# One-core adaLN block: the second norm on the transposes, a reordered drain, and experts in 24 packed groups

## The chip, the cores and the metric

The kernel runs on one core of one Trainium2 chip. The metric is the time of one execution in microseconds on the device; lower is better. The profiled execution is one of them, with its own time.

## What the kernel computes

The input x holds 8 images of 256 tokens with 256 channels, all in fp32. The block has two halves.

```python
mod = silu(c) @ wmod                      # six rows per image: sa, ca, ga, sb, cb, gb
h = layernorm(x) * (1 + ca) + sa
x = x + ga * attention(h)                 # 16 heads of 16, two chunks of 128 tokens, decaying linear attention
h = layernorm(x) * (1 + cb) + sb
x = x + gb * (routed(h) + shared(h))      # 64 experts, hidden size 96, each token picks 6
# routed: an expert keeps the first CAP = 48 tokens that pick it, in token order; the rest are dropped
h1 = silu(buf @ w_gate[e]) * (buf @ w_up[e]);  out = h1 @ w_down[e]     # buf: [48, 256], w_gate: [256, 96]
shared = (silu(h @ ws_gate) * (h @ ws_up)) @ ws_down
```

Attention projects q, k and v with ternary weights, and its output passes two root-mean-square norms before the output projection. The router takes a sigmoid of `h @ gate_w`, chooses 4 of 8 groups of experts and then 6 experts, and scales their weights to a sum of 2.5.

## The kernel before, in words

Each engine has its own program, written out by hand, and they meet at semaphores. Nothing plans the order at run time: on each engine the work runs as its program lists it.

**Image steps.** `token_steps(step, B + 1)` runs steps 0 to 9 on TensorE, ScalarE and VectorE. In step s the attention of image s runs, together with the output projection, the second norm and the logits of image s − 1, and the routing of image s − 2. TensorE's order in a step (L1271) is: `out_stats`, `project_qkv`, `scores` of tile 0, `project_out`, `first_state`, `values` of tile 0, `scores` of tile 1, `shared_down` and `positions` of image s − 2, `invert` of image s − 3, `norm2_transpose`, `values` of tile 1, `logits`, `norm1_transpose` of the next image, `gate_up`. The second norm goes through three engines. VectorE writes z, the normalized rows (L652, called from `norm_apply`). POOL multiplies and adds the modulation rows (L423, L427) and puts the result in `h2row`, which is also what is stored in DRAM for the gathers. TensorE transposes `h2row` (L1219), and ScalarE copies the transposes to `h2T` (L498), which the logits (L1229) and the shared expert's gate and up products (L1239) read. The last two steps, 8 and 9, and what follows them are the drain: no new image comes in, and the routing of the last images is finished.

**Indices.** `slots` (VectorE, L891) gives each pick a row number, 64 rows per expert. `ramps` (ScalarE, L542, 12 activations) and `invert` (TensorE, L1267) turn row numbers into a table of picks, and `indices` (L930) writes `tok_ix`, the token of each row, and `y_ix`, where the result goes.

**Expert phase.** The 64 experts run as 32 pairs of 2 x 64 rows, of which at most 48 each are used. POOL gathers the 128 rows of a pair from DRAM with an indirect DMA (`get`, L471), 14 pairs ahead, and scatters the results with another (`put`, L478), both in one queue: after the first 14 gathers a put and a get take turns. TensorE transposes the rows (L1324) to `xt`, multiplies with gate and up at once (L1335: the 64 rows are the stationary operand, 192 columns of weights move through), transposes the hidden rows (L1342), and multiplies with the down weights (L1348). Two experts lie on two halves of the columns of the array. ScalarE does tanh and two copies for each pair, VectorE one copy and four small operations. fp32 matmuls show as two records each, with a weight load of their own for each; transposes show as one. SP loads the experts' weights four at a time into a ring of nine; seven loads wait for pairs to finish.

**Tail.** When all puts have landed, SP reads all results back (L349) and VectorE, TensorE and ScalarE sum and store them. The change leaves it as it is.

## Time and profile before

| | |
|---|---|
| median of 3 runs | 407.47 us (406.32 to 414.48) |
| profiled execution, its own time | 411.82 us |
| its span | 410.1 us |
| TensorE matmul busy | 308.0 us (75%), 2480 records |
| VectorE busy | 247.3 us (60%) |
| ScalarE busy | 132.9 us (32%) |
| POOL busy | 116.7 us (28%) |
[...]

Busy time is the time in which an engine ran instructions. PE stands for TensorE's matmuls, PEld for its weight loads, which overlap matmuls. [...] In a timeline row the first number is the start from the beginning of the span, the second the length of the group; "x8" is the number of records in it, "128*64 128x192" a stationary operand of 128 rows and 64 columns with 192 columns moving through. What stands in brackets is the idle time ahead of the row and what ended it.

### The profile page before, as it was taken

How to read it: one execution, taken by the hardware profiler on the slowest of the kernel's cores; microseconds unless marked ns; L12 is line 12 of the kernel's file. 1: busy time of each engine (PE TensorE's matmuls, PEld its weight loads, DVE VectorE, ACT ScalarE, POOL GpSimd, SP SyncE). 2: the span in 40 equal slices, each digit the busy share in tenths (PEclk: the TensorE clock that was granted, in tenths of full speed). 3: DMA queues.
4: the chain of work that ended last, by engine and by line, in shares of the span. 5: the costliest groups of instructions: out<-in, count | busy, mean ns of one | idle time of the engine just before them, and what ended most of it. 6: DMA issues, size and time to landing. Idle time of an engine off the chain costs nothing.

```text
span 410.1 us, 7031 instructions
## 1 busy us (share of the span) xinstructions
PE 308.0 (75%) x2480; PEld 225.5 (55%) x2480; DVE 247.3 (60%) x933; ACT 132.9 (32%) x365; POOL 116.7 (28%) x146
## 2 busy tenths in 40 slices
PE   3695994985959969969599682616999899916754
PEld 3572783874847848748488472413555444405543
DVE  3757036676787797777875868643555533304864
ACT  5330230512443615524436151541444422410000
POOL 5210103202220132022300303017777777530000
PEclk9999597996997979969879777656999955776999
DMA  5940699999702324014123000004899994139992
GB/s 177 321 159 10 229 325 215 184 345 223 266 32 76 120 72 154 34 40 153 34 83 110 34 0 32 3 32 112 184 267 252 265 257 119 39 144 417 412 402 85
DMA packets 52707, 65.82 MB, mean 161 GB/s; under 512 B 4446, under 2 KB 47568, under 8 KB 52672
## 3 DMA queue, kind: packets, MB, share of 16 engines
q1 hardware_dynamic: 34224, 42.66, 36.6%
q10 hardware_dynamic: 15376, 15.47, 10.8%
q0 software_dynamic: 3072, 7.25, 7.0%
q8 instruction: 20, 0.33, 0.3%
q14 instruction: 15, 0.12, 0.1%
HBM read 46.03 MB, written 21.53 MB: 165 GB/s over the span
## 4 chain that ended last, share of the span: by engine, by line
PE 35%; issue 25%; DVE 13%; DMA 11%; POOL 10%; ACT 4%; SPq 1%; POOLq 0%; DVEq 0%
DMA egu<-y_dram 7%; PE ps_s L1335 6%; PE ps_o L1211 4%; DMA scm<-h_dram,tok_ix 3%; POOL rstd L413 2%; PE ps_o L1207 2%; PE ps_c L1348 2%; POOL h2row L427 2%; POOL z L423 2%; PE ps_a L1115 2%; PE ps_c L1239 2%; PE ps_o L1348 2%; PE ps_a L1219 2%; PE ps_s L1342 2%; PE ps_b L1324 2%
## 5 line engine op out<-in xcount | busy, mean ns | idle before, releaser
L413 POOL TENSOR_TENSOR rstd<-ve,half_exp 128x2 f32<-128x2 f32 x15 | 11.1, 738 | 152.0 <-DVE ve L646 152.0
L806 DVE TENSOR_TENSOR scm<-ps_s,decay 128x2048 f32<-128x2048 f32 x16 | 36.6, 2286 | 15.2 <-PE ps_s L1190 15.2
L1219 PE MATMUL ps_a<-ident,h2row 128*128 128x128 f32 x32 | 8.9, 434 | 36.2 <-POOL h2row L427 36.2
L1335 PE MATMUL ps_s<-egu,x 128*64 128x192 f32 x256 | 33.4, 389 | 0.0
L542 ACT ACTIVATE h_both<-rise,place 128x128 bf16<-128x128 f32 x96 | 28.9, 402 | 2.0 <-DVE place L911 2.0
L1028 DVE TENSOR_TENSOR egu<-egu 128x1536 f32<-128x1536 f32 x8 | 14.1, 1758 | 21.4 <-DMA egu<-y_dram 21.4
L1361 PE MATMUL ps_a<-egu,ident 128*128 128x256 f32 x48 | 13.4, 436 | 17.9 <-DVE egu L1028 17.9
L1219 PEld LDWEIGHTS ps_a<-ident,h2row 128*128 128x128 f32 x32 | 5.7, 216 | 37.3 <-POOL h2row L427 37.3
L1211 PE MATMUL ps_o<-scm,v_eo 128*32 128x128 f32 x512 | 26.0, 348 | 0.0
L498 ACT ACTIVATE h2T<-ps_a 128x512 f32<-128x512 f32 x8 | 4.8, 597 | 65.0 <-PE ps_a L1219 65.0
L1006 DVE SCALAR_TENSOR_TENSOR z<-z,ps_s 128x96 f32<-128x96 f32 x32 | 8.1, 254 | 26.3 <-ACT z L604 26.2
L1335 PEld LDWEIGHTS ps_s<-egu,x 128*64 128x64 f32 x256 | 18.5, 156 | 7.5 <-issue 2.9
L604 ACT ACTIVATE z<-ps_s 128x96 f32<-128x96 f32 x32 | 8.0, 251 | 43.3 <-PE ps_s L1335 43.3
L1361 PEld LDWEIGHTS ps_a<-egu,ident 128*128 128x128 f32 x48 | 10.2, 220 | 21.1 <-issue 13.6
L1115 PE MATMUL ps_a<-h_both,w_qkv 128*128 128x256 f32 x64 | 19.0, 449 | 3.0 <-ACT h_both L522 3.0
L1173 PE MATMUL ps_c<-w_proj,oT 128*128 128x256 f32 x64 | 15.8, 389 | 4.6 <-ACT v_eo L498 4.0
L1211 PEld LDWEIGHTS ps_o<-scm,v_eo 128*32 128x32 f32 x512 | 16.1, 134 | 5.1 <-issue 3.6
L1190 PE MATMUL ps_s<-qT,k_eo 32*128 32x128 f32 x512 | 18.8, 283 | 0.0
L1190 PEld LDWEIGHTS ps_s<-qT,k_eo 32*128 32x128 f32 x512 | 15.7, 186 | 4.2 <-issue 4.2
L1239 PE MATMUL ps_c<-h2T,ws_gu 128*96 128x256 f32 x64 | 18.0, 431 | 0.0
L1115 PEld LDWEIGHTS ps_a<-h_both,w_qkv 128*128 128x128 f32 x64 | 13.7, 226 | 5.4 <-issue 3.4
L1124 PE MATMUL ps_b<-h_both,w_qkv 128*128 128x256 f32 x64 | 16.2, 398 | 0.0
(241 smaller groups left out, 733.3 us busy)
## 6 DMA issues: line engine op xcount, KB each, us to landing
y_dram<-y_zeros ACTq DMA_DIRECT2D x8, 1536.0 KB, 6.4
egu<-y_dram SPq DMA_DIRECT2D x16, 768.0 KB, 11.0
egu<-in_L_ffn_w_gate SPq DMA_DIRECT2D x16, 384.0 KB, 11.5
egu<-in_L_ffn_w_up SPq DMA_DIRECT2D x16, 384.0 KB, 12.2
ed<-in_L_ffn_w_down SPq DMA_DIRECT2D x16, 384.0 KB, 13.2
mod_b<-mod_dram SPq DMA_DIRECT2D x8, 384.0 KB, 3.9
h_dram<-h2row SPq DMA_DIRECT2D x8, 320.0 KB, 2.3
pre<-in_L_attn_x SPq DMA_DIRECT2D x8, 256.0 KB, 6.2
```

The source lines that it names most:

```text
L413: g.tensor_tensor(out_, in_, half_exp[:, which], ALU.pow).then_inc(S[done], 1)
L542: last = a.activation(ramp[:, n], rise[:], ACT.Relu, bias=place[:, n // TOPK, n % TOPK:n % TOPK + 1])
L806: v.tensor_tensor(scm[:].rearrange("p r j q t -> p (r j q t)"), ps_s[:].rearrange("p r n -> p (r n)"), decay[:].rearrange("p r j q t -> p ...
L1115: last = mm.matmul(ps_a[:, N * j:N * j + N], w_qkv[:, k, P * j:P * j + P], hT[:, k], start=(k == 0), stop=(k == KC - 1))
L1124: last = mm.matmul(ps_b[:, N * j:N * j + N], w_qkv[:, k, C + P * j:C + P * j + P], hT[:, k], start=(k == 0), stop=(k == KC - 1))
L1190: last = mm.matmul(ps_s[:, r, col:col + T], k_eo[q][32 * r:32 * r + 32, j, ts], qT[32 * r:32 * r + 32, j, ts], start=True, stop=True)
L1211: last = mm.matmul(dst[32 * r:32 * r + 32], vq, scm[:, r, j, q], start=(q == 0 and not tile), stop=(q == 1), skip_group_check=True)
L1219: last = mm.transpose(ps_a[:, N * j + T * i:N * j + T * i + T], h2row[b % HBUF][:, i, P * j:P * j + P], ident[:])
L1239: last = mm.matmul(ps_c[0:F, N * g_:N * g_ + N], ws_gu[:, k, g_], h2T[:, k], start=(k == 0), stop=(k == KC - 1))
L1335: last = mm.matmul(e_gups[n][rows].rearrange("p (g f) -> p g f", f=F), xt[n][:, k, rows], egu[:, slot // 2, :, 2 * (slot % 2) + half, k], ...
L1348: last = mm.matmul(e_dn[n][rows, :], e_ht[n][:, rows], ed[:, slot // 2, 2 * (slot % 2) + half], start=True, stop=True)
L1361: last = mm.matmul(ysum[b % 2][:, C * i:C * i + C], ident[:], y[:, i, j], start=(j == 0), stop=(j == 2))
```

## The change

The second norm. TensorE transposes z itself as soon as VectorE has written it. ScalarE, which copied the transposes, now applies scale and bias in two activations (`norm2_out`), from columns of the modulation that 16 small matmuls in step 0 produce (`norm2_columns`); SP waits for these before it loads expert weights over the matrix that they read. POOL still makes `h2row` for the store. The logits move ahead of the values of tile 1, `shared_down` moves from before `positions` to behind those values, and `project_out` writes another bank (`ps_a`) with a wait on k_lam instead of one on v.

The drain. `token_steps` runs steps 0 to 7 only, and the rest is written out: the order of the last two images' work on TensorE, ScalarE and VectorE is new, the shared part's outputs of images 6 and 7 come after the indices, VectorE makes 5 of the last 12 ramps, and three banks are used in place of one.

The expert phase. An expert has 48 rows instead of 64, without gaps, so that 128 rows gathered together (a group) belong to 3 or 4 experts: 24 groups, 8 blocks of 8 experts and 3 groups. Gate and up now have the weights (96 columns) as the stationary operand and an expert's 48 columns of `xt` moving through, once for gate and once for up; the result is already transposed, and the transposes of the hidden rows and their copies are gone. tanh and the two products run once for a block, on 384 columns. The down product takes 32 rows at a time, on four strips of the array, and a second time for the strips in which two experts meet. Gathers and scatters number 24 each.

```diff
-SLOTS = 64
-SHIFT = 56
+SLOTS = 48
+SHIFT = 64
 ROWS = E * SLOTS
 KEYS = C + E
...
+GROUPS = ROWS // P
+BLOCKS = E // 8
+PER = GROUPS // BLOCKS
+WIDE = PER * P
...
+        own = sb("own", [P, PER, 8])
+        w_one = sb("w_one", [P, 2, 8])
+        xt = [mod_b[i][:].rearrange("p a c -> p (a c)").rearrange("p (k r) -> p k r", k=KC) for i in range(NBUF)]
+        gate_buf = w_qkv[:].rearrange("p k c -> p (k c)")
+        e_exp = [gate_buf[0:F, WIDE * i:WIDE * i + WIDE] for i in range(NBUF)]
+        e_h = [gate_buf[0:F, WIDE * (NBUF + i):WIDE * (NBUF + i) + WIDE] for i in range(NBUF)]
...
+        e_gate = [ps_s[0:F, 2 * i, 0:WIDE] for i in range(NBUF)]
+        e_up = [ps_s[0:F, 2 * i + 1, 0:WIDE] for i in range(NBUF)]
...
+            sp.wait_ge(S["m_mm"], 4)
...
-            for k in range(PAIRS // 2 - QUADS):
-                sp.wait_ge(S["dnp"], 2 * k + 2)
+            for k in range(E // 4 - QUADS):
+                sp.wait_ge(S["dnp"], PER * (k // 2) + 2 + k % 2)
                 load_quad(QUADS + k, k)
...
-                g.tensor_tensor(z2[:], z2[:], spread(mod_b[b % 2][:, 2], 1, NT), ALU.mult).then_inc(S["h2_mul"], 1)
+                seen(pool, S[f"st_h{b % HBUF}"], 16 * (b // HBUF))
+                rows = h2row[b % HBUF][:, :, 0:C]
+                g.tensor_tensor(rows, z2[:], spread(mod_b[b % 2][:, 2], 1, NT), ALU.mult).then_inc(S["h2_mul"], 1)
                 pool.wait_ge(S["h2_mul"], b + 1)
-                seen(pool, S["h2t_done"], b - 1)
-                seen(pool, S[f"st_h{b % HBUF}"], 16 * (b // HBUF))
-                g.tensor_tensor(h2row[b % HBUF][:, :, 0:C], z2[:], spread(mod_b[b % 2][:, 1], 1, NT),
-                                ALU.add).then_inc(S["h2_ready"], 1)
+                g.tensor_tensor(rows, rows, spread(mod_b[b % 2][:, 1], 1, NT), ALU.add).then_inc(S["h2_ready"], 1)
...
+            def norm2_out(b):
+
+                act.wait_ge(S["h2t_done"], b + 1)
+                act.wait_ge(S["m_cols"], 2)
+                for j in range(KC):
+                    last = a.activation(h2T[:, j], ps_a[:, N * j:N * j + N], ACT.Identity,
+                                        scale=mod_cols[:, 6 + j, b:b + 1], bias=mod_cols[:, 4 + j, b:b + 1])
+                last.then_inc(S["h2T_ready"], 1)
...
+            token_steps(step, B - 1)
+            ramps(B - 3, NT * TOPK)
+            tanh_shared(B - 2)
+            norm2_out(B - 1)
+            exponentials(B - 1)
+            gates(B - 2)
+            ramps(B - 2, NT * TOPK)
+            tanh_shared(B - 1)
+            gates(B - 1)
+            ramps(B - 1, RAMPS)
+
+            def weigh(q):
+                act.wait_ge(S["dnp"], q + 1)
+                act.wait_ge(S["wcol_ready"], q + 1)
+                seen(act, S[f"st_put{q % OBUF // 2}"], 32 * (q // OBUF))
+                copy(e_out[q % OBUF], e_dn[q % NBUF], wcol[q % WBUF][:, 0:1]).then_inc(S["e_evac"], 1)
+
+            def block_step(k):
+                if k >= 1:
+                    for q in range(PER * (k - 1), PER * k - 1):
+                        weigh(q)
+                if k < BLOCKS:
+                    act.wait_ge(S["gup"], k + 1)
+                    seen(act, S["gh_ready"], k - 1)
+                    a.activation(e_exp[k % NBUF], e_gate[k % NBUF], ACT.Tanh, scale=0.5).then_inc(S["ge_exp"], 1)
+                if k >= 1:
+                    weigh(PER * k - 1)
+
+            block_steps(block_step)
 
             for b in range(B):
...
+            token_steps(step, B - 1)
+            par, hb = (B - 1) % 2, (B - 1) // 2
+            router_scores(B - 2)
+            out_norms(B - 1, par)
+            shared_out(B - 3, par)
+            residual(B - 1, par, hb)
+            shared(B - 2)
+            seen(dve, S["h2_mul"], B - 1)
+            seen(dve, S["h2t_done"], B - 1)
+            norm_apply(B - 1, [x2[par][:, i] for i in range(NT)], mv2, rstd2, z2, "ln2", "z2_ready")
+            router_choice(B - 2)
+            router_scores(B - 1)
+            add_picks(B - 3)
+            slots(B - 2)
+            router_choice(B - 1)
+            add_picks(B - 2)
+            slots(B - 1)
+            last_ramps()
             add_picks(B - 1)
             indices()
-
-            def pair_step(q):
-                if not at_end(q, PAIRS - 1):
-
...
+            def take_rows(q):
+                m, x, w = q % PER, q % XBUF, q % WBUF
+                dve.wait_ge(S["xtp"], q + 1)
+                seen(dve, S["gup"], q // PER - 1)
+                v.tensor_copy(xt[q // PER % NBUF][:, :, P * m:P * m + P], e_xt[q % NBUF].rearrange("p (k r) -> p k r", k=KC)
+                              ).then_inc(S["xt_taken"], 1)
+                v.tensor_tensor(w_one[:, q % 2], xr[x][:, C + 8 * (q // PER):C + 8 * (q // PER) + 8], own[:, m],
+                                ALU.mult).then_inc(S["w_part"], 1)
+
+            def take_weights(q):
+                dve.wait_ge(S["w_part"], q + 1)
+                seen(dve, S["e_evac"], q + 1 - WBUF)
+                v.tensor_reduce(wcol[q % WBUF], w_one[:, q % 2], AX_X, ALU.add).then_inc(S["wcol_ready"], 1)
...
+            def block_step(k):
+                if k == 0:
+                    for q in range(PER):
+                        take_rows(q)
+                        take_weights(q)
+                else:
+                    n = (k - 1) % NBUF
+                    dve.wait_ge(S["ge_exp"], k)
+                    v.scalar_tensor_tensor(out=e_exp[n], in0=e_exp[n], scalar=1.0, in1=e_gate[n],
                                            op0=ALU.add, op1=ALU.mult).then_inc(S["silu_step"], 1)
-                    dve.wait_ge(S["silu_step"], q + 1)
-                    v.scalar_tensor_tensor(out=e_h[n], in0=e_gu[n], scalar=0.5, in1=e_gups[n][:, F:2 * F],
+                    dve.wait_ge(S["silu_step"], k)
+                    seen(dve, S["dnp"], PER * (k - 2))
...
             def project_out(b):
-                seen(pe, S["sh_ready"], b)
-                seen(pe, S["v_taken"], min(b + 2, B) if isinstance(b, int) else b + 2)
+                pe.wait_ge(S["rr_a"], min(b + 2, B))
+                pe.wait_ge(S["klam_ready"], min(b + 2, B))
                 for i in range(NT):
                     for k in range(KC):
-                        last = mm.matmul(ps_c[:, C * i:C * i + C], oT[:, i, k], w_proj[:, k],
+                        last = mm.matmul(ps_a[:, C * i:C * i + C], oT[:, i, k], w_proj[:, k],
                                         start=(k == 0), stop=(k == KC - 1))
...
             def norm2_transpose(b):
-                pe.wait_ge(S["h2_ready"], b + 1)
+                pe.wait_ge(S["z2_ready"], b + 1)
                 for j in range(KC):
                     for i in range(NT):
-                        last = mm.transpose(ps_a[:, N * j + T * i:N * j + T * i + T], h2row[b % HBUF][:, i, P * j:P * j + P],
-                                           ident[:])
+                        last = mm.transpose(ps_a[:, N * j + T * i:N * j + T * i + T], z2[:, i, P * j:P * j + P], ident[:])
...
                     scores(s, 1)
                 if has_two:
-                    shared_down(s - 2)
                     positions(s - 2)
                 if s >= 3:
                     invert(s - 3)
+                if before(s, 1):
+                    norm2_columns()
                 if has_prev:
                     norm2_transpose(s - 1)
+                if has_prev:
+                    logits(s - 1)
                 if cur:
                     values(s, 1)
-                if has_prev:
-                    logits(s - 1)
+                if has_two:
+                    shared_down(s - 2)
                 if nxt:
                     norm1_transpose(s + 1)
-                if has_prev:
+                if has_prev and s < B - 1:
                     gate_up(s - 1)
 
-            token_steps(step, B + 1)
-
+            token_steps(step, B - 1)
+
+            out_stats(B - 1)
+            project_out(B - 1)
+            gate_up(B - 2)
+            norm2_transpose(B - 1)
+            logits(B - 1)
+            positions(B - 2)
+            invert(B - 3)
+            gate_up(B - 1)
+            positions(B - 1)
+            invert(B - 2)
+            pe.wait_ge(S["hot_ready"], B + 1)
             invert(B - 1)
             pe.wait_ge(S["picks_added"], B)
             pe.wait_ge(S["c_const"], 14)
-            pe.wait_ge(S["f5"], B)
-            mm.matmul(ps_o[:, 0:2 * PAIRS], unramp[:], picks[:], start=True, stop=True).then_inc(S["unramped"], 1)
+            pe.wait_ge(S["lg_exp"], B)
+            mm.matmul(ps_b[:, 0:2 * GROUPS], unramp[:], picks[:], start=True, stop=True).then_inc(S["unramped"], 1)
+            for b in range(B - 2, B):
+                shared_down(b)
 
             pe.wait_ge(S["pre_ready"], B)
             pe.wait_ge(S["slots_ready"], B)
 
-            def pair_step(q):
...
+            def gate_up_of(e):
+                n, col, slot = e // 8 % NBUF, SLOTS * (e % 8), e // 4 % QUADS
+                if e % 8 == 0:
+                    pe.wait_ge(S["xt_taken"], PER * (e // 8 + 1))
+                    seen(pe, S["gh_ready"], e // 8 + 1 - NBUF)
+                if e % 4 == 0:
+                    pe.wait_ge(S[f"ld_quad{slot}"], 48 * (e // 4 // QUADS + 1))
+                for half, ps in enumerate((e_gate[n], e_up[n])):
                     for k in range(KC):
-                        last = mm.transpose(e_xt[n][:, P * k:P * k + P], xr[x][:, k:C:KC], ident[:])
-                    last.then_inc(S["xtp"], 1)
-                if not before(q, 0) and not at_end(q, PAIRS):
-                    n, slot = q % NBUF, q % RING
-                    pe.wait_ge(S["xt_taken"], q + 1)
-
-                    if slot % 2 == 0:
-                        pe.wait_ge(S[f"ld_quad{slot // 2}"], 48 * (q // RING + 1))
-                    for half in range(2):
-                        rows = slice(SLOTS * half, SLOTS * half + SLOTS)
-                        for k in range(KC):
-                            last = mm.matmul(e_gups[n][rows].rearrange("p (g f) -> p g f", f=F), xt[n][:, k, rows],
-                                             egu[:, slot // 2, :, 2 * (slot % 2) + half, k],
-                                             start=(k == 0), stop=(k == KC - 1))
+                        last = mm.matmul(ps[:, col:col + SLOTS], egu[:, slot, half, e % 4, k], xt[n][:, k, col:col + SLOTS],
+                                        start=(k == 0), stop=(k == KC - 1))
+                if e % 8 == 7:
                     last.then_inc(S["gup"], 1)
-                if not before(q, 1) and not at_end(q, PAIRS + 1):
-                    n = (q - 1) % NBUF
-                    pe.wait_ge(S["gh_ready"], q)
-                    mm.transpose(e_hts[n], e_h[n], ident[:]).then_inc(S["htp"], 1)
-                if not before(q, 2):
-                    n, slot = q % NBUF, (q - 2) % RING
-                    pe.wait_ge(S["ht_taken"], q - 1)
-                    for half in range(2):
-                        rows = slice(SLOTS * half, SLOTS * half + SLOTS)
-                        last = mm.matmul(e_dn[n][rows, :], e_ht[n][:, rows], ed[:, slot // 2, 2 * (slot % 2) + half], start=True, stop=True)
-                    last.then_inc(S["dnp"], 1)
-
-            pair_steps(pair_step)
-
-            pe.wait_ge(S["e_evac"], PAIRS)
-            pe.wait_ge(S["xt_taken"], PAIRS)
+
+            def rows_out(q):
+
+                n, h = q % NBUF, e_h[q // PER % NBUF]
+                if q % PER == 0:
+                    pe.wait_ge(S["gh_ready"], q // PER + 1)
+                seen(pe, S["e_evac"], q + 1 - NBUF)
+                first, second = [], []
+                for t in range(4):
+                    at = P * q + 32 * t
+                    ea, eb = at // SLOTS, (at + 31) // SLOTS
+                    first.append((t, eb, 32))
+                    if ea != eb:
+                        second.append((t, ea, SLOTS * eb - at))
+                for t, e, rows in first + second:
+                    col = P * (q % PER) + 32 * t
+                    last = mm.matmul(e_dn[n][32 * t:32 * t + rows], h[:, col:col + rows], ed[:, e // 4 % QUADS, e % 4],
+                                    start=True, stop=True)
+                last.then_inc(S["dnp"], 1)
+
+            def block_step(k):
+                if k == 0:
+                    for q in range(PER):
+                        rows_in(q)
+                for e in range(8):
+                    if k < BLOCKS:
+                        gate_up_of(8 * k + e)
+                    if k + 1 < BLOCKS and e in (0, 3, 6):
+                        rows_in(PER * (k + 1) + e // 3)
+                    if k >= 1 and e in (2, 5, 7):
+                        rows_out(PER * (k - 1) + e // 3)
+
+            block_steps(block_step)
```

## Rows read from the trace of the kernel before

**Rows 1.** Busy time by stage: window, us, busy us (records) by engine, clock, DMA.
```profile
45.00:237.00 192.00, 157.28 (x1576) 130.15 (x1574) 134.74 (x534) 73.12 (x188) 36.45 (x40) 0.86 0.51 139
...
275.00:360.00 85.00, 77.55 (x480) 39.66 (x480) 36.69 (x162) 30.82 (x96) 62.45 (x63) 0.80 0.74 181
```

**Rows 2.** Timeline of an image step: start, us, engine, line, operation, [idle <-releaser].
```profile
167.84 1.97 PE L1173 MATMUL ps_c<-w_proj,oT 128*128 128x256 f32 x8 [0.59 <-ACT v_eo L498]
...
177.96 1.11 PE L1219 MATMUL ps_a<-ident,h2row 128*128 128x128 f32 x4 [4.06 <-POOL h2row L427]
...
179.43 1.08 PE L1211 MATMUL ps_o<-scm,v_eo 128*32 128x128 f32 x16
...
174.48 0.73 DVE L652 TENSOR_SCALAR z<-x,mv,rstd 128x256 f32<-128x256 f32 x2 [0.33 <-POOL rstd L413]
...
183.90 1.02 ACT L522 ACTIVATE h_both<-ps_a,mod_cols 128x256 f32<-128x256 f32 x2 [0.17 <-PE ps_a L1093]
```

**Rows 3.** Timeline of the drain, VectorE and ScalarE.
```profile
228.93 0.73 DVE L652 TENSOR_SCALAR z<-x,mv,rstd 128x256 f32<-128x256 f32 x2 [0.88 <-POOL rstd L413]
...
274.77 0.18 DVE L943 CAST tok_ix<-tok_f 128x32 uint32<-128x32 f32 x1
...
267.79 3.61 ACT L542 ACTIVATE h_both<-rise,place 128x128 bf16<-128x128 f32 x12 [2.00 <-DVE place L911]
```

**Rows 4.** Timeline of the expert phase, TensorE and POOL.
```profile
281.97 1.55 PE L1335 MATMUL ps_s<-egu,x 128*64 128x192 f32 x8
...
328.33 0.51 PE L1324 MATMUL ps_b<-ident,scm 128*128 128x128 f32 x2 [1.59 <-DMA scm<-h_dram,tok_ix]
...
334.81 0.70 PE L1324 MATMUL ps_b<-ident,decay 128*128 128x128 f32 x2
335.44 1.56 PE L1335 MATMUL ps_s<-egu,x 128*64 128x192 f32 x8
...
337.31 1.12 PE L1348 MATMUL ps_c<-ed,s_h 96*64 96x256 f32 x4
338.36 0.70 PE L1324 MATMUL ps_a<-ident,decay 128*128 128x128 f32 x2
...
359.30 0.60 PE L1348 MATMUL ps_o<-ed,s_h 96*64 96x256 f32 x4
...
315.74 1.02 POOL L478 DMA_INDIRECT y_dram<-h_both,y_ix  x1 [0.31 <-issue]
317.06 1.03 POOL L471 DMA_INDIRECT scm<-h_dram,tok_ix  x1 [0.30 <-ACT oT L498]
...
362.34 0.99 POOL L478 DMA_INDIRECT y_dram<-osq,y_ix  x1 [0.30 <-issue]
```

**Rows 5.** Busy time and granted clock in six windows.
```profile
45.80:49.30 3.50, 3.50 (x13) 3.14 (x14) 0.16 (x1) 1.28 (x3) 0.69 (x1) 0.50 0.36 119
49.40:52.70 3.30, 3.30 (x9) 2.58 (x9) 0.00 (x0) 0.60 (x1) 0.72 (x1) 0.50 1.03 275
...
275.00:281.00 6.00, 0.68 (x2) 0.32 (x2) 0.81 (x5) 0.00 (x0) 4.36 (x5) 0.50 0.28 70
...
175.70:182.40 6.70, 4.44 (x41) 3.16 (x42) 5.57 (x15) 0.68 (x2) 2.13 (x2) 0.50 0.20 59
...
288.00:328.00 40.00, 38.74 (x283) 21.13 (x280) 21.57 (x95) 18.48 (x57) 30.84 (x31) 1.00 1.03 244
329.50:353.00 23.50, 23.50 (x101) 10.08 (x97) 7.55 (x34) 6.86 (x21) 17.68 (x18) 0.50 0.63 161
```

**Rows 6.** Weight loads: two timeline rows, two lines' durations (ns min/median/max).
```profile
162.51 0.95 PE L1133 MATMUL ps_a<-stat_w,h_both 128*128 128x1 f32 x8
...
236.63 1.97 PE L1229 MATMUL ps_b<-gate_sb,h2T 128*128 128x64 f32 x8
...
L1133 PEld LDWEIGHTS ps_a<-stat_w,h_both x64: 190/192/192, 24.1 to 217.7; 128*128 128x128 f32 x64
...
L1239 PEld LDWEIGHTS ps_c<-h2T,ws_gu x64: 163/163/283, 74.4 to 259.6; 128*96 128x96 f32 x64
```

More of the change, by code:

```diff
@@ L267, in token_steps, with block_steps @@
                 step(t, t % 2, t // 2, max(t - 1, 0) // 2)
-        def pair_steps(step):
-            for q in range(-1, PAIRS + 2):
-                step(q)
+        def block_steps(step):
+            for k in range(BLOCKS + 1):
+                step(k)
         def before(v, start):
@@ L436, in unramp_table @@
                                     base=-i, channel_multiplier=-1).then_inc(S["c_const"], 1)
+                g.affine_select(out=own[:], in_=own[:], pattern=[[-P, PER], [SLOTS, 8]], compare_op=ALU.is_ge, fill=0.0,
+                                base=SLOTS - 1, channel_multiplier=-1).then_inc(S["c_const"], 1)
             def step(s):
@@ L484, in _ @@
             pool.wait_ge(S["st_fill"], 16 * B)
-            for q in range(PAIRS):
+            for q in range(GROUPS):
                 put(q)
-                if AHEAD + q < PAIRS:
+                if AHEAD + q < GROUPS:
                     get(AHEAD + q)
@@ L534, in gates, with ramps @@
                 last.then_inc(S["w_ready"], 1)
-            def ramps(b):
+            def ramps(b, upto):
                 act.wait_ge(S["slots_ready"], b + 1)
+                act.wait_ge(S["c_half"], 2)
                 seen(act, S["v_done"], min(b + 4, B))
                 seen(act, S["inv_done"], b)
-                for n in range(NT * TOPK):
+                for n in range(upto):
                     last = a.activation(ramp[:, n], rise[:], ACT.Relu, bias=place[:, n // TOPK, n % TOPK:n % TOPK + 1])
@@ L570, in step @@
                 if s >= 3:
-                    ramps(s - 3)
+                    ramps(s - 3, NT * TOPK)
                 if s >= 2:
@@ L574, in step @@
                 if has_prev:
-                    act.wait_ge(S["h2t_done"], s)
-                    copy(h2T[:].rearrange("p j t -> p (j t)"), ps_a[:]).then_inc(S["h2T_ready"], 1)
+                    norm2_out(s - 1)
+                if has_prev:
+                    exponentials(s - 1)
                 if cur:
@@ L992, in _ @@
+            router_choice(B - 2)
[6 more added lines that the diff above has]
+            last_ramps()
             add_picks(B - 1)
             indices()
-            def pair_step(q):
-                if not at_end(q, PAIRS - 1):
-                    n = (q + 1) % NBUF
-                    dve.wait_ge(S["xtp"], q + 2)
-                    seen(dve, S["gup"], q)
-                    v.tensor_copy(xt[n].rearrange("p k r -> p (k r)"), e_xt[n]).then_inc(S["xt_taken"], 1)
-                if not before(q, 0) and not at_end(q, PAIRS):
-                    n = q % NBUF
-                    dve.wait_ge(S["ge_exp"], q + 1)
-                    v.scalar_tensor_tensor(out=e_gu[n], in0=e_exp[n], scalar=1.0, in1=e_gups[n][:, 0:F],
+            shared(B - 1)
@@ L1021, in _ @@
-            pair_steps(pair_step)
+                if k + 1 < BLOCKS:
+                    for q in range(PER * (k + 1), PER * (k + 2)):
+                        take_rows(q)
+                        take_weights(q)
+            dve.wait_ge(S["c_const"], 15)
+            block_steps(block_step)
             def half_sums(b):
@@ L1083, in gate_rows, with norm2_columns @@
                 last.then_inc(S["m_mm"], 1)
+            def norm2_columns():
+                pe.wait_ge(S["state_ready"], 1)
+                for i in range(4):
+                    for k in range(KC):
+                        last = mm.matmul(ps_b[:, B * i:B * i + B], wmod_sb[:, k, 3 * C + P * i:3 * C + P * i + P], c_cols[:, k],
+                                        start=(k == 0), stop=(k == KC - 1))
+                last.then_inc(S["m_mm"], 1)
             def norm1_transpose(b):
```

206 lines of the change are left out of this document (109 added, 97 removed).

## The prediction

> **What bounds the kernel now.** I read the page first, for the stages and the uneven clock. The busy table by stage comes next [rows 1]: image steps to 237 us, a drain to 275, the expert phase to 360, then a tail that the change doesn't touch. TensorE is busy 157.3 of 192.0 us in the image steps and 77.6 of 85.0 in the expert phase. The timeline of one image step shows where it waits [rows 2], that of the drain the chain to the gather indices [rows 3], that of the expert phase the cost of a pair and of POOL's indirect DMAs [rows 4]. The windows [rows 5] put the granted clock beside busy time.
>
> In an image step TensorE waits 4.06 us for POOL's second norm row, and 0.59 us for the copies of v ahead of the output projection [rows 2]. The expert phase has two limits of nearly one size. POOL needs 1.33 us from one indirect DMA to the next [rows 4]; 64 of them make 85 us. TensorE needs 2.12 us for a pair at 2.4 GHz (283 records in 40.0 us, 15 a pair) [rows 5] and 3.55 us at 1.2 GHz (334.81 to 338.36) [rows 4].
>
> **Image steps.** The z rows of two images two steps apart begin at 174.48 and 228.93: a step is 27.2 us [rows 2, 3]. The projection now writes ps_a and waits for k_lam instead of v: −0.59. From z (ends 175.21) to the values of tile 1 it is 3.7 us now (2.75 for POOL's multiply and add, 0.9 for the transposes) [rows 2]. After, it is 0.9 of transposes, 1.0 for ScalarE's two scaled copies instead of one (the pair at 183.90 has their shape) [rows 2], and the logits, which move ahead of the values: 8 records at 0.10 to 0.21 us [rows 6], say 1.3; with handovers 3.4, so −0.3. Behind the values the logits go and the shared down projection comes, each about a microsecond: −0.1. POOL's two passes stay, beside other work; the router's tail on VectorE comes forward, where it waited. ScalarE's wait for the transposes holds up the exponential and the copy of the outputs, both of which come after it anyway. Seven steps at −1.0: **−7**. Ends: 0, and −23 if the clock no longer falls, since 6.7 us a step run at 1.2 GHz (0.50 from 175.7 to 182.4) [rows 5]. I take −7, as TensorE still waits twice in that stretch (2.5 us before the transposes, 1.1 for ScalarE) and its row there is the nearest. The 16 extra matmuls of the first step (16 x 0.10 to 0.21, 1.7 to 3.4 us once) lie in front of a mask that VectorE has not reached; cover gone, they cost that. SP's new wait for them puts off the first weight loads, which nobody reads before 282 [rows 4].
>
> **Drain.** From the z of image 6 (228.93) to tok_ix (274.77) it is 45.8 us now [rows 3]. I laid the new order out with the same durations: POOL's 2.7 us leaves the path of the last image, the shared part's outputs (two passes of VectorE each) go behind the index chain, and of the last 12 ramps (3.61 us) [rows 3] ScalarE does 7 (2.1 us) beside VectorE's 5. Against this the last projection and gate products stay in series. Sum 41: **−5**, ends −9 and 0.
>
> **Expert phase, per block of 8 experts.** Gate and up exchange operands. Now 64 rows are the weights and 192 columns move; 4 matmuls a pair. After, 96 weight columns are loaded for each 48 moving columns, 4 matmuls an expert: 32 a block, 64 records. The trace has no such shape. Eight records with 128 weight columns take 0.95 us at 2.4 GHz with 1 moving column, 1.97 us at 1.2 GHz with 64 [rows 6]. That is 0.12 and 0.25 each with the last one's latency in it, 0.10 and 0.21 apart without; as one column or 64 makes so little difference, the load sets them. A load of 96 columns is shorter (163 against 190 ns) [rows 6]; by columns it is 0.16 at 1.2 GHz, 0.08 at 2.4. Ends at 1.2 GHz: 0.09 (only moving columns count: 8 records of 192 take some 1.5 us on two strips at once [rows 4], so one of 48 takes 1.5/8 x 2/4) and 0.21 (as 128). I take 0.16, since both rows are bound by loads.
> At 1.2 GHz a block is: 64 x 0.16 = 10.2; three sets of transposes at 0.63 [rows 4] = 1.9; three groups of rows out. There 2 records in a row on one strip of the array take 1.05 (337.31 to 338.36) [rows 4]; four strips run at once, as in the values (16 records in 1.0) [rows 2], and then one or two strips that hold a second expert run again: 1.9 a group, 5.7. Switches between kinds of product, an estimate at 0.2 each from the 3.55 us of a pair that hold some 2.8 of streaming, add 1.2. Block: **19.0 us**. The first has no rows out (12.9); after the last come tanh, two products and three groups (7.7). Sum 12.9 + 7 x 19.0 + 7.7 = 154.
> At 2.4 GHz: 5.4 + 1.3 + 3.0 + 0.2 = 9.9 a block, 81 in all.
> Start: the first gate product comes at 281.97, 7.0 after tok_ix [rows 3, 4]; after, it needs three gathers, so 8.9. Now the last product begins at 359.30 and the last put at 362.34, three behind, since POOL is late [rows 4]; with 48 DMAs (64 us) POOL waits for TensorE and the tail starts 2 us sooner behind it. From tok_ix to the end of products: 84.6 now, 8.9 + 154 = 163 after: +78, −2: **+76**. VectorE and ScalarE had 36.7 and 30.8 us in this stage [rows 1] and lose work; TensorE covers them. SP's weight loads wait for rows out of the blocks before, four blocks ahead.
>
> **Which clock.** The phase starts at 1.2 GHz: TensorE idles before it and has 0.50 from 275 to 281 [rows 5]. Being busy does not bring 2.4 GHz by itself: from 329.5 to 353.0 TensorE was busy 23.50 of 23.50 us on pairs and had 0.50 throughout; from 45.8 to 49.3, busy all the time with one-column products and then the first of long ones, it had 0.50, and the rise came only after 49.4 to 52.7, in which nothing but 256-column products ran [rows 5]. A packed block has no such stretch; its matmuls are shorter than any pair's. So nearest is the row that stayed low, and I take 1.2 GHz for the whole phase.
> [...]
>
> **Sum.** The profiled execution took 411.82 us for a span of 410.1, 4.3 over the median of 407.47 (runs 406.32 to 414.48). −7 −5 +76 = +64 on it is 476; on the median, **471 us**. Its own range: the block 17 to 21 (−14, +14), clock of the image steps, drain: 448 to 486.
>
> **Rivals.**
> 1. The clock rises in the first block and stays. For it: pairs kept 1.00 for 40 us [rows 5]. Against: it has to rise first. 90 instead of 163 us behind tok_ix, so +5.6 −2: −8, **399 us**, 388 to 410. It decides if a block takes under some 11 us. Not slower. Chance 0.22, half of it faster by 2%.
> 2. The clock is high in part of the phase, after a stretch where rows out lie dense, and falls at a wait for a gather, as it did after the one before 328.33 in this trace [rows 4]: four blocks of each, 76 − 4 x 9.1 = +40, **435 us**. Chance 0.08.
> 3. Weight loads hide behind other work, and POOL stays the limit with 48 DMAs: 64 us in place of 85. −12 −21: **374 us**. For it, TensorE loads beside products; against it, the one-column rows [rows 6]. Chance 0.10.
> 4. The forecast, 1.2 GHz throughout: 0.60.
>
> **Numbers.** Slower by over 2% (415.6): 0.60 + 0.08 = 0.68. Faster (399.3): 0.11 + 0.10 = 0.21. Within 2%, about what a measurement of this kernel can tell from no change: 0.11. 471 is the likeliest case's. The range must take in most of the first rival to leave no more than 2 in 10 out: 390 to 484.
>
> **What would show it.** The granted clock from the first gate product to the last rows out: 0.50 throughout, against 1.00 for rival 1. The time from one block to the next: 19, or 9.9. The distance of gate records: 0.16, or 0.08; half of either is rival 3, with POOL without gaps. tok_ix some 12 us sooner; z 26.2 us apart; transposes of the second norm 0.1 us behind z. The forecast is wrong by its largest term if the clock rises, by the next if four strips don't run at once.

## The result and the profile after

The changed kernel takes **464.7 us** (median of 10 runs, 462.40 to 467.38), the kernel before 408.92 beside it (10 runs, 406.32 to 414.48): ratio 1.1375 (95% interval 1.1338 to 1.1413), slower by 56 us. All ratios are of fast runs, so that they can differ a little from the quotient of the medians: a few runs of the kernel before were slower at a lower granted clock, such as 417.94 us at 0.815 beside 405.91 at 0.846. The profiled execution took 464.36 us for a span of 462.6; before it was 411.82 and 410.1. The mean granted clock fell from 0.838 to 0.731. It is a share of full speed: 1.00 and 0.50 are the values that last for long in these traces, and a window that holds both has one between (0.52 from 281.50 to 285.00 before). The profiles give no frequency; where the forecast and the expectations write 2.4 and 1.2 GHz, the traces have 1.00 and 0.50.

The windows say where it went. Columns as in [rows 1]; the boundaries follow the stages of this kernel.
```profile
45.00:231.00 186.00, 162.08 (x1536) 133.20 (x1534) 129.09 (x520) 74.85 (x193) 34.90 (x39) 0.86 0.50 145
231.00:263.00 32.00, 20.91 (x124) 15.97 (x124) 23.98 (x136) 13.27 (x40) 5.76 (x6) 0.66 0.04 13
...
270.00:422.00 152.00, 140.87 (x820) 105.98 (x820) 27.67 (x93) 15.28 (x32) 48.71 (x48) 0.50 0.35 101
```
The third row is the packed phase: TensorE is busy 140.87 of 152.00 us, 93%, and its granted clock is 0.50 throughout. In the pairs of before it had 1.00 for 40 us [rows 5].

Two timelines give the chain of stages (start, us, engine, line, operation, idle before with its releaser): VectorE's z of image 6 and the gather indices,
```profile
229.48 0.73 DVE L691 TENSOR_SCALAR z<-x,mv,rstd 128x256 f32<-128x256 f32 x2 [0.91 <-POOL rstd L425]
...
268.94 0.18 DVE L1002 CAST tok_ix<-tok_f 128x24 uint32<-128x24 f32 x1
```
and TensorE's rows of the packed phase.
```profile
277.47 1.52 PE L1456 MATMUL ps_s<-mod_b,egu 128*96 128x48 f32 x8 [0.52 <-DVE mod_b L1081]
...
329.94 1.52 PE L1456 MATMUL ps_s<-mod_b,egu 128*96 128x48 f32 x8
331.26 0.65 PE L1444 MATMUL ps_b<-ident,h2row 128*128 128x128 f32 x2
331.70 2.69 PE L1456 MATMUL ps_s<-mod_b,egu 128*96 128x48 f32 x16
334.32 1.94 PE L1476 MATMUL ps_o<-ed,w_qkv 96*32 96x256 f32 x12
336.19 1.52 PE L1456 MATMUL ps_s<-mod_b,egu 128*96 128x48 f32 x8
...
351.76 1.94 PE L1476 MATMUL ps_c<-ed,w_qkv 96*32 96x256 f32 x12
...
409.74 1.08 PE L1476 MATMUL ps_o<-ed,w_qkv 96*32 96x256 f32 x8
...
412.24 1.92 PE L1476 MATMUL ps_o<-ed,w_qkv 96*32 96x256 f32 x10
```
L1456 is the gate and up products, L1444 the transposes of a group of rows in, L1476 rows out. Only one rows out in a block has 12 records, so from one such row to the next (334.32 to 351.76) is one block: 17.44 us. Eight gate records take 1.32 to the start of the next row (329.94 to 331.26), which is 0.16 each.

Against [rows 3, 4] the span of 462.6 less 410.1, +52.5, splits so: z of image 6 at 229.48 against 228.93, +0.55; from there to tok_ix 39.46 against 45.84, −6.4; from tok_ix to the start of the last products 143.3 (268.94 to 412.24) against 84.5, **+58.8**; from there to the last put 3.27 (its row is below) against 3.04, +0.2; the tail 47.1 against 47.8, −0.7.

One image step, TensorE (L1321 the transposes of the second norm, L1330 the logits, L1351 the shared down projection):
```profile
147.05 0.66 PE L1321 MATMUL ps_a<-ident,z 128*128 128x128 f32 x4 [2.21 <-DVE z L691]
148.82 1.78 PE L1330 MATMUL ps_b<-gate_sb,h2T 128*128 128x64 f32 x8 [1.11 <-ACT h2T L580]
150.39 0.74 PE L1309 MATMUL ps_o<-q_lam,state 128*128 128x128 f32 x2
...
153.81 2.08 PE L1351 MATMUL ps_b<-ws_d,s_h 96*128 96x256 f32 x4
155.68 0.70 PE L1192 MATMUL ps_a<-ident,z 128*128 128x128 f32 x4
156.22 1.89 PE L1342 MATMUL ps_c<-h2T,ws_gu 128*96 128x256 f32 x8
...
166.97 1.99 PE L1275 MATMUL ps_a<-w_proj,oT 128*128 128x256 f32 x8
...
174.47 0.65 PE L1321 MATMUL ps_a<-ident,z 128*128 128x128 f32 x4 [2.21 <-DVE z L691]
```
The wait of 4.06 us [rows 2] has become two, of 2.21 and 1.11. A step still takes 27.42 (147.05 to 174.47), against 27.2 before. The windows of two of its stretches:
```profile
149.00:155.60 6.60, 6.60 (x48) 4.94 (x49) 5.12 (x32) 1.36 (x3) 0.70 (x1) 0.50 0.19 62
...
156.30:174.40 18.10, 15.82 (x177) 13.50 (x175) 13.52 (x56) 9.79 (x27) 2.91 (x4) 1.00 0.30 107
```
Most of the logits, the values and the shared down projection run at 0.50, the rest of the step at 1.00. The steps are not all alike: three take 27.42, but from 174.47 it is 29.08 to the next, as the low clock lasts through gate and up there (3.16 us instead of 1.89):
```profile
184.05 3.16 PE L1342 MATMUL ps_c<-h2T,ws_gu 128*96 128x256 f32 x8
...
203.55 1.05 PE L1321 MATMUL ps_a<-ident,z 128*128 128x128 f32 x4 [2.20 <-DVE z L691]
```
And POOL at the end of the phase:
```profile
412.93 0.98 POOL L493 DMA_INDIRECT y_dram<-k_eo,y_ix  x1 [0.82 <-ACT k_eo L513]
414.22 0.98 POOL L493 DMA_INDIRECT y_dram<-h_both,y_ix  x1 [0.30 <-issue]
415.51 0.98 POOL L493 DMA_INDIRECT y_dram<-h_both,y_ix  x1 [0.30 <-issue]
```

### The profile page after: what moved, and what is told of

The parts are those of the page before. It is cut to its first block, busy times and chain, and to the rows that moved or that the text cites. A ratio compares the mean times of both kernels' runs of the same rounds, so it can differ in the third digit from the quotient of the medians.

```text
span 462.6 us, 7608 instructions
## 1 busy us (share of the span) xinstructions
PE 384.0 (83%) x2832; PEld 301.2 (65%) x2832; DVE 236.3 (51%) x870; ACT 118.2 (26%) x304; POOL 101.1 (22%) x133
## 4 chain that ended last, share of the span: by engine, by line
PE 56%; issue 21%; DVE 9%; DMA 6%; ACT 4%; POOL 3%; SPq 0%; POOLq 0%; DVEq 0%
PE ps_s L1456 18%; PE ps_c L1476 5%; PE ps_o L1476 4%; PE ps_a L1214 4%; DMA egu<-y_dram 4%; PE ps_o L1313 3%; PE ps_b L1330 3%; PE ps_c L1342 3%; PE ps_o L1309 2%; PE ps_b L1351 2%; PE ps_o L1266 2%; DVE egu L1118 1%; POOL rstd L425 1%; PE ps_a L1321 1%; PE ps_b L1502 1%
## 5 line engine op out<-in xcount | busy, mean ns | idle before, releaser
L1456 PEld LDWEIGHTS ps_s<-mod_b,egu 128*96 128x96 f32 x512 | 87.2, 279 | 17.6 <-issue 16.7
L1456 PE MATMUL ps_s<-mod_b,egu 128*96 128x48 f32 x512 | 89.6, 359 | 0.5 <-DVE mod_b L1081 0.5
L1081 DVE COPY mod_b<-ps_b 128x256 f32<-128x256 f32 x12 | 5.1, 425 | 45.1 <-PE ps_b L1444 45.1
L1081 DVE COPY mod_b<-ps_a 128x256 f32<-128x256 f32 x12 | 5.1, 425 | 42.5 <-PE ps_a L1444 42.4
L1476 PE MATMUL ps_c<-ed,w_qkv 96*32 96x256 f32 (+1 forms) x128 | 23.1, 635 | 0.0
L1476 PE MATMUL ps_o<-ed,w_qkv 96*32 96x256 f32 (+1 forms) x128 | 23.1, 635 | 0.0
L1502 PEld LDWEIGHTS ps_a<-egu,ident 128*128 128x128 f32 x48 | 10.5, 225 | 18.9 <-issue 13.0
L1330 PE MATMUL ps_b<-gate_sb,h2T 128*128 128x64 f32 x64 | 14.3, 398 | 8.9 <-ACT h2T L580 8.9
L1321 PE MATMUL ps_a<-ident,z 128*128 128x128 f32 x32 | 5.7, 303 | 18.8 <-DVE z L691 18.8
L1330 PEld LDWEIGHTS ps_b<-gate_sb,h2T 128*128 128x128 f32 x64 | 12.8, 296 | 11.0 <-ACT h2T L580 11.0
L1275 PE MATMUL ps_a<-w_proj,oT 128*128 128x256 f32 x64 | 17.7, 424 | 0.0
```

The lines of the kernel that those rows point to most:

```text
L1275: last = mm.matmul(ps_a[:, C * i:C * i + C], oT[:, i, k], w_proj[:, k], start=(k == 0), stop=(k == KC - 1))
L1330: last = mm.matmul(ps_b[:, E * i:E * i + E], h2T[:, k, T * i:T * i + T], gate_sb[:, k], start=(k == 0), stop=(k == KC - 1))
L1456: last = mm.matmul(ps[:, col:col + SLOTS], egu[:, slot, half, e % 4, k], xt[n][:, k, col:col + SLOTS], start=(k == 0), stop=(k == KC - 1))
L1476: last = mm.matmul(e_dn[n][32 * t:32 * t + rows], h[:, col:col + rows], ed[:, e // 4 % QUADS, e % 4], start=True, stop=True)
L1502: last = mm.matmul(ysum[b % 2][:, C * i:C * i + C], ident[:], y[:, i, j], start=(j == 0), stop=(j == 2))
```

## The experiments

My theory: the packed phase runs at 0.50 because nothing in it raises the clock, and there a block costs by its weight loads. The rivals were that the packed phase is slow in itself, that the low clock comes from how the changed drain ends, that only TensorE's idle time counts for the clock, and that the moving columns set the distance of the gate records.

**Each half alone.** The first kernel has the image steps and drain of the change and the 32 pairs of before with their 64 slots; the second the reverse.

> The changed image steps and drain, with the 32 pairs of before as the expert phase. Theory: the parts add up. The z rows of image 6 came 0.55 us later after the change (229.48 against 228.93), the drain behind them took 39.5 us instead of 45.8, and the pairs take what they took (84.6 us from the indices to the last product): about 402 us, 6 under before, ratio 0.985. Rival, the parts are coupled through the clock: other gaps bring other stretches at 1.2 GHz among the pairs, and the time lies anywhere from 396 to 412.

> The packed expert phase behind the image steps and drain of before. Theory: the whole slowdown is the expert phase, +58.8 us between the indices and the last product, and the start of the phase is at 1.2 GHz here too: 467 us, granted clock 0.50 throughout the blocks, 17.4 us a block. Rival, the low clock comes from how the changed drain ends: the blocks run at 2.4 GHz here and the time is 400 to 415.

Image steps alone: 403.44 us (401.44 to 404.42), ratio 0.9878, interval 0.9815 to 0.9942. Packed alone: 468.93 (468.43 to 470.38), ratio 1.1477, 1.1401 to 1.1553. By these ratios, on 409.9 us of the kernel before beside them, that is −5.0 and +60.5, together the +56 of the whole within their intervals. In the first, tok_ix came at 267.98 (274.77 before), and z of image 6 at 230.23: the gain is the drain's, not the steps'. In the second, the granted clock was 0.50 from 265.0 to 435.7, so the low clock does not need the changed drain.

**The same phase at a granted clock of 1.00.** Four long products, whose result nobody reads, are put ahead of the first rows in, where TensorE waits for the gathers, and one behind each of the first three.
```diff
+            def fill(n, ps):
+                for _ in range(n):
+                    mm.matmul(ps, ident[:], w_proj[:, 0], start=True, stop=True)
...
                 if k == 0:
+                    fill(4, ps_c[:, C:2 * C])
                     for q in range(PER):
                         rows_in(q)
+                        fill(1 if q < PER - 1 else 1, ps_c[:, C:2 * C])
```

> The changed kernel with 7 extra matmuls of 256 moving columns into an unused half bank: 4 before the first rows are transposed, then one behind each of the first three groups. Theory: a block is slow because it runs at 1.2 GHz and because nothing in it lifts the clock; once lifted it may hold. Then a block takes 9 to 10 us and the time is 400 to 412. If it is lifted and falls again, the time is between that and 465, by how long it held. Rival, the cost is in the shapes and not in the clock: 465 to 467 whatever the clock.

It took **408.06 us** (405.60 to 408.50), ratio 0.9964, 0.9934 to 0.9994: 56.6 us back for seven matmuls. Windows of TensorE about the fillers (columns as above), and the phase behind them:
```profile
271.00:274.70 3.70, 2.07 (x4) 1.17 (x4) 2.79 (x5) 0.00 (x0) 3.09 (x3) 0.50 0.32 78
274.80:278.40 3.60, 3.60 (x9) 2.82 (x10) 0.00 (x0) 0.00 (x0) 2.75 (x3) 0.52 0.48 120
...
278.40:360.00 81.60, 77.03 (x823) 60.56 (x821) 24.38 (x88) 15.27 (x32) 42.62 (x43) 1.00 0.66 165
```
Its timeline (L1443 the fillers, L1449, L1461, L1481 rows in, gate and up, rows out):
```profile
274.79 3.69 PE L1443 MATMUL ps_c<-w_proj,ident 128*128 128x256 f32 x8 [1.51 <-DVE pre L940]
...
280.54 0.88 PE L1461 MATMUL ps_s<-mod_b,egu 128*96 128x48 f32 x8
...
292.60 1.07 PE L1481 MATMUL ps_o<-ed,w_qkv 96*32 96x256 f32 x12
...
297.33 1.48 PE L1461 MATMUL ps_s<-mod_b,egu 128*96 128x48 f32 x16
...
302.15 1.07 PE L1481 MATMUL ps_c<-ed,w_qkv 96*32 96x256 f32 x12
```
The clock rises at the end of 3.69 us in which TensorE ran nothing but the 256-column fillers and then stays at 1.00 over the very blocks that could not raise it: a block takes 9.55 us (292.60 to 302.15), and 16 gate records 1.48 instead of 2.69. So the packed phase is slow by its clock.

**The same time filled with short products.** At the same places fourteen products of one column each, about as long in time.
```diff
-                for _ in range(n):
-                    mm.matmul(ps, ident[:], w_proj[:, 0], start=True, stop=True)
+                for _ in range(4 * n // 2):
+                    mm.matmul(ps[:, 0:1], ident[:], w_proj[:, 0, 0:1], start=True, stop=True)
```

> The same places filled with 14 matmuls of one moving column behind 128 weight columns, which keep TensorE busy equally long at 1.2 GHz (0.43 us each against 0.85). Theory: what went before each rise in the traces were long products, and loads do not lift the clock: it stays 0.50, and the time is 465 to 467. Rival, busy time lifts it: same result as with the long filler.

One run: 468.08 us, 1 over the upper end of what was expected. TensorE's first fillers and the window of the phase:
```profile
273.70 3.58 PE L1443 MATMUL ps_c<-w_proj,ident 128*128 128x1 f32 x16 [1.51 <-DVE pre L940]
```
```profile
278.40:360.00 81.60, 81.60 (x485) 65.78 (x488) 15.79 (x61) 7.16 (x15) 27.40 (x28) 0.50 0.49 137
```
The wait ahead of them is the same 1.51 us, they fill 3.58 us instead of 3.69, and afterwards TensorE is busy 81.60 of 81.60 us at 0.50. In this pair of kernels, what raised the clock is not that the gap was filled but what filled it.

**Fillers in every wait.** If the clock also eats the image steps' gain, holding it should bring that back. The changed kernel gets four long products between `attn_ready` and the transposes of the second norm, two ahead of the logits' wait for h2T, five ahead of the wait for `pre_ready` and one behind each of the first three rows in. A kernel with the pairs of before and the changed image steps gets the same in its steps and eight at the start of the pairs; the kernel before gets eight in its 4 us wait and eight at the start of the pairs.
```diff
-                pe.wait_ge(S["h2T_ready"], b + 1)
...
+                for _ in range(2):
+                    mm.matmul(ps_b[:, C:2 * C], ident[:], w_proj[:, 0], start=True, stop=True)
+                pe.wait_ge(S["h2T_ready"], b + 1)
...
+                    pe.wait_ge(S["attn_ready"], s)
+                    for _ in range(4):
+                        mm.matmul(ps_a[:, 0:C], ident[:], w_proj[:, 0], start=True, stop=True)
                     norm2_transpose(s - 1)
```

> The changed kernel with extra long matmuls in three places: 4 in the wait for z ahead of the transposes of the second norm and 2 in the wait for ScalarE ahead of the logits, in each image step, and 5 + 3 ahead of and between the first groups of the expert phase. Theory: the change gained nothing in the image steps (z of image 6 at 229.48 against 228.93) since the logits and the shared down projection now run at 1.2 GHz behind the waits. With the clock held at 2.4 GHz a step takes about 24 us instead of 27.4, z of image 6 comes near 207, and the time is 382 to 390 (408.1 with the filler of the expert phase alone). Rival, the step is bound elsewhere (VectorE's order): steps of 26 to 27.4 and 400 to 408, whatever the clock.

> The kernel before with the same treatment: 8 long matmuls in the 4 us wait for the second norm's row of each image step, 8 ahead of the first gathered rows. Theory: 4.4 of the 6.7 us at 1.2 GHz in a step are busy, so a step loses 2.2 us: seven steps, 15 us; the expert phase stays bound by POOL. 390 to 396 against 409. Rival, the filler delays as much as it gains: 405 to 412.

> The changed image steps and drain with the pairs of before (403.4 us without filler), and the same filler in both waits of the image steps and 8 ahead of the first rows. Theory: -21 to -23 in the image steps as in the run with everything filled, the expert phase stays at the 85 us of 64 indirect DMAs: 379 to 386. Against the all-filled packed kernel it tells what packing is worth at 2.4 GHz: the packed phase took 86 us from the indices to its last product with the long filler, so within 5 us of each other. Rival: 400 to 404.

All are faster than both kernels: the slowest run of each lies under the fastest of the kernel before beside them (405.91). Changed kernel with fillers: **379.01 us** (377.33 to 380.28), ratio 0.9292, 0.9237 to 0.9347. Changed steps with pairs: **378.39** (377.44 to 381.11), 0.9283, 0.9231 to 0.9335. Kernel before with fillers: 398.29 (396.20 to 400.23), 0.9787, 0.9706 to 0.9869. None came in the range expected of it: the first is 3.0 us under it and the second 0.6, the kernel before is 2 us over, its step having gained 1.4 us where 2.2 were expected; why was not followed up. Steps and phase of the first, and two of its step rows:
```profile
53.00:223.00 170.00, 161.97 (x1668) 133.50 (x1667) 138.91 (x564) 78.36 (x205) 36.43 (x40) 1.00 0.53 148
...
251.00:332.00 81.00, 77.62 (x826) 61.09 (x824) 24.39 (x88) 15.28 (x32) 43.61 (x44) 1.00 0.65 168
```
```profile
162.02 0.66 PE L1321 MATMUL ps_a<-ident,z 128*128 128x128 f32 x4 [0.39 <-DVE z L691]
...
186.32 0.66 PE L1321 MATMUL ps_a<-ident,z 128*128 128x128 f32 x4 [0.39 <-DVE z L691]
```
and the steps of the kernel before with its fillers:
```profile
146.25 0.66 PE L1219 MATMUL ps_a<-ident,h2row 128*128 128x128 f32 x4 [0.54 <-POOL h2row L427]
172.05 0.66 PE L1219 MATMUL ps_a<-ident,h2row 128*128 128x128 f32 x4 [0.54 <-POOL h2row L427]
```
With the clock held a step is 24.30 us in the changed kernel and 25.80 in the one before; without, 27.42 and 27.2. The reordered step is worth 1.5 us only where the clock doesn't fall in it. In total time the packed phase is worth nothing even at a granted clock of 1.00: 379.01 and 378.39 can't be told apart. From tok_ix to the last put it is 87.3 us packed (244.43 to 331.77) and 84.3 in pairs (245.46 to 329.74).

**What sets the distance of the gate records.** One kernel moves 24 of 48 columns (the other half of each expert's slots is left out), one loads 64 of 96 weight columns (the last 32 hidden columns are left out).
```diff
-                        last = mm.matmul(ps[:, col:col + SLOTS], egu[:, slot, half, e % 4, k], xt[n][:, k, col:col + SLOTS],
+                        last = mm.matmul(ps[:, col:col + 24], egu[:, slot, half, e % 4, k], xt[n][:, k, col:col + 24],
...
-                        last = mm.matmul(ps[:, col:col + SLOTS], egu[:, slot, half, e % 4, k], xt[n][:, k, col:col + SLOTS],
+                        last = mm.matmul(ps[0:64, col:col + SLOTS], egu[:, slot, half, e % 4, k, 0:64], xt[n][:, k, col:col + SLOTS],
```

> The changed kernel, leaving out half of the rows: each gate and up matmul moves 24 of an expert's 48 columns behind the same 96 weight columns. Theory: at 1.2 GHz the weight load sets the distance of the records (0.16 us), so nothing changes: a block stays at 17.4 us and the time at 464 to 466. Rival, the moving columns set it: a block loses up to 5 us, 40 us in all, 425 to 440.

> The changed kernel, leaving out the last 32 hidden columns of gate and up: each of these matmuls loads 64 weight columns instead of 96 and moves the same 48 columns. Theory: the distance of the records falls with the load, from 0.16 to 0.11 us at 1.2 GHz: 64 x 0.05 = 3.4 us less for a block, 27 us in all, 436 to 440. Rival, a load costs the same whatever its columns: 464 to 466.

One run each: 463.69 and 445.13 us, both at 0.50 in the phase. Half the moving columns:
```profile
301.65 1.48 PE L1456 MATMUL ps_s<-mod_b,egu 128*96 128x24 f32 x8
302.96 0.67 PE L1444 MATMUL ps_a<-ident,decay 128*128 128x128 f32 x2
...
308.34 2.65 PE L1456 MATMUL ps_s<-mod_b,egu 128*96 128x24 f32 x16
```
Two thirds of the weight columns:
```profile
300.82 1.09 PE L1456 MATMUL ps_s<-mod_b,egu 128*64 128x48 f32 x8
301.84 0.70 PE L1444 MATMUL ps_b<-ident,decay 128*128 128x128 f32 x2
302.48 1.94 PE L1456 MATMUL ps_s<-mod_b,egu 128*64 128x48 f32 x16
```
Sixteen records take 2.69 us in the changed kernel, 2.65 and 1.94 here: at 0.50 half the moving columns save next to nothing, a third of the weight columns saves a quarter. From 8 to 16 records it is 1.17 more in the changed kernel (2.69 − 1.52) and for 24 columns moved (2.65 − 1.48), and 0.85 for 64 loaded, which is 0.15, 0.15 and 0.11 each. The kernel with 64 weight columns gained some 20 us where 25 to 29 were expected; part of it goes to the transposes of rows in, from whose start to the next gate record it is now 0.64 (301.84 to 302.48) instead of 0.44. Why this distance grew was not tried.

## Why the forecast was right, point by point

**Sign, size and mechanism came as forecast**: 464.7 against 471, by the case taken as likeliest. The granted clock is 0.50 from the first gate product to the last rows out.

**The clock argument: the outcome came, but the rows chosen for it were not all that the trace had.** It rested on two: pairs busy 23.50 of 23.50 us at 0.50, and a rise behind nothing but 256-column products [rows 5] (0.50 to 52.70, 1.00 from 54.00 to 60.00). The packed phase repeats the first over 152 us, the long fillers the second, and the short ones show that equally busy time doesn't do: 81.60 of 81.60 us busy at 0.50. The levels of 2.4 and 1.2 GHz in its sums are shown by no run; the runs showed 1.00 and 0.50, a block of 9.55 us at the one and of 17.44 at the other. But the trace of before has rises behind other work too. In the image steps it rises behind the transposes and the values, whose records move 128 columns (TensorE is busy 4.44 us up to 182.4) [rows 2, 5]; the next window has 1.00:
```profile
182.40:200.00 17.60, 17.01 (x174) 14.78 (x175) 13.04 (x64) 11.16 (x30) 2.08 (x3) 1.00 0.26 92
```
Two lie in the pairs:
```profile
281.50:285.00 3.50, 3.50 (x18) 2.00 (x20) 1.48 (x6) 0.25 (x1) 2.89 (x3) 0.52 0.55 124
...
353.50:359.50 6.00, 5.91 (x48) 3.15 (x46) 2.57 (x12) 3.13 (x10) 2.95 (x3) 1.00 0.05 17
```
The clock rises at about 285 (1.00 from there to 288.00, and on to 328.00 [rows 5]) and 353, and ahead of both TensorE ran nothing but pairs. So "nearest is the row that stayed low" was a choice among rows that disagree, and that the packed blocks would not raise the clock couldn't be read from them: it was partly luck. The runs show it: 152 us at 0.50 here, 170 with the packed phase alone, and ten runs of the changed kernel within 462.40 to 467.38. "Its matmuls are shorter than any pair's" does not fit either, since rows out move 256 columns as the pairs' down products do. Behind the last gate products TensorE does nothing but rows out, and the clock stays low:
```profile
408.00:414.10 6.10, 6.10 (x42) 2.05 (x42) 1.10 (x2) 1.91 (x4) 1.97 (x2) 0.50 0.07 25
```
Why the clock rises behind pairs and full-width fillers and not behind these is not shown by any run.

**Block, 19.0 forecast, 17.44 measured.** Gate records 0.16 apart, as forecast (1.32 for 8; 64 of them 10.5 us instead of 10.2): the bound of 0.09 by moving columns is refuted by the kernel with 24 of them. Rows out: 1.86 (334.32 to 336.19) against 1.9. Rows in was mis-sized, 0.44 (331.26 to 331.70) against 0.63: 0.6 a block. The rest is the term "switches between kinds of product", 1.2, carried over from a pair; the rows follow one another without it. Seven blocks: −10.9.

**First and last block, 20.6 forecast** beside the seven of 19.0; from 277.47 to 412.24 less 7 x 17.44 it is 12.7. For 1.9 of the difference the forecast's sum is to blame: it counts 163 us to the end of the last rows out, but compares them with 84.6, which end where the last product of before starts. The last three groups overlap, all begun within 2.5 us (409.74 to 412.24), where the sum had them one behind another with tanh and two products ahead. The start, 8.5 us from tok_ix to the first gate product, was given as 8.9.

**Last put, −2 forecast, +0.2 measured.** The forecast said that POOL waits for TensorE with 48 DMAs. It does inside the phase, but the last three groups are finished so close together that their puts stand in a row behind one another at the end (412.93, 414.22, 415.51), as three did before.

**Drain, −5 forecast, −6.4 measured**: as laid out, a little better.

**Image steps, −7 forecast, +0.55 measured: this is the step that failed.** Its other parts came: the output projection follows without a wait (166.97), and from the end of z (146.99) to the values at 150.39 it is 3.4 us as written, with the logits in it. What failed is "behind the values the logits go and the shared down projection comes, each about a microsecond: −0.1". Shared down ran at a granted clock of 1.00 before, and that size was taken over:
```profile
172.30 1.13 PE L1248 MATMUL ps_b<-ws_d,s_h 96*128 96x256 f32 x4
...
183.70 1.89 PE L1239 MATMUL ps_c<-h2T,ws_gu 128*96 128x256 f32 x8
```
Now it lies in the stretch at 0.50 and takes 1.87 us to the next record (153.81 to 155.68) instead of 0.96. From the values to gate and up it was 4.83 (178.87 to 183.70) and is 5.83 (150.39 to 156.22): +1.0 where −0.1 was forecast, and the output projection and the shorter wait together give only 0.9. The slow stretch is as long as before, 6.6 against 6.7 us, but TensorE is busy in all of it, where it was for 4.44. The other end given there, −23 "if the clock no longer falls", is nearly what the fillers bring: a step of 24.30 instead of 27.2, and z of image 6 at 209.72, −19.2. The drain gained by them too: 34.7 us to tok_ix (244.43) instead of 39.46.

**Rivals.** The first said 399 us with the clock up: its block of 9.9 was measured at 9.55, and the kernel came at 408.06, as the image steps' −7 were missing and the first gate product came at 10.9 behind tok_ix instead of 8.9 (269.68 to 280.54). Its condition, that the phase brings the clock up by itself, is what failed. The second, part of the phase at the high clock, did not come; the stretch of dense rows out that it named is the one from 408.00, and the clock stayed at 0.50. The third, weight loads hidden beside other work, fell with the kernel of 64 weight columns: 20 us less for a third fewer columns loaded.

The errors of the terms add up: +7.5 image steps, −1.4 drain, −19.2 from tok_ix to the last products, +2.2 last put, −0.7 tail, −11.6 together; +64 was forecast and +52.5 measured, by the spans. An error of 7.5 and one of 19 have opposite signs, so the total looks better than its parts: that is luck.

## What to carry to other kernels

Before splitting long matmuls into many short ones, look in the trace for what TensorE did ahead of each rise of the granted clock: the packed blocks held 1.00 over 81.60 us once they had it, and over 152 us from 0.50 they did not reach it. List all the rises, not only the one that fits. Where TensorE waits anyway, try a few long products whose result nobody reads: seven gave back 56.6 us here. Price every moved operation at the clock of the stretch that it moves to: the shared down projection took 0.96 us at 1.00 and takes 1.87 at 0.50. This packing saved transfers (24 gathers and 24 scatters instead of 32 each) and added weight loads (64 gate and up records for 8 experts instead of 32), and it saved no time: with fillers it is 87.3 us from tok_ix to the last put, and 84.3 in pairs.

## What the runs showed that I had not expected

- Seven long matmuls, some 5 us, gave back 56.6 us (464.7 to 408.06): the level once reached was kept over 81.60 us of products that never raised it in 152.
- In the image steps one wait of 4.06 us became two of 2.21 and 1.11, and the clock still fell in the steps (0.50 from 149.00 to 155.60); with long products inside, it stayed at 1.00 over 170 us.
- The fillers were worth more than the half of the change that helped (−1.2%, 403.44 us): −2.1% on the kernel before (398.29), −7.2% together with the reordered steps and drain (378.39).
- At the end of the packed phase 6 us of nothing but 256-column products on 16 or 32 weight columns left the clock at 0.50, while 3.69 us of them on 128 raised it.
